# Attention inside a mixture-of-experts block: convolution as five shifted matmuls that accumulate in PSUM with the numerators

### What is the reference?

```
x = x + 0.5 * ffn(LN(x));  x = x + attn(LN(x));  x = x + 0.5 * ffn(LN(x))

def attn(h):                        # 8 heads of 16
    q, k, v, g = h@Wq.T, h@Wk.T, h@Wv.T, h@Wg.T
    q, k = rope(q), rope(k)
    num = scale * q @ (k.T @ v) + sum_s v         # per head
    den = scale * q @ sum_s k + S                 # S = 256
    o = num / den + conv5(v, lepe_w) + lepe_b     # depthwise over the tokens, zero padded
    return (o * g) @ Wo.T

def ffn(h):                         # 8 experts, top 1, hidden 512
    p = softmax(h @ Wr + br); e = argmax(p)
    return max(p) * (gelu(h @ W1[e] + b1[e]) @ W2[e] + b2[e])
```

### Which lines change?

The value projection and the convolution become one operation: five weights `convw[:, k] = Wv * tap k` are multiplied with the padded, transposed, normalized rows `xaT`, shifted by k - 2 tokens, and add up in one PSUM bank. The reciprocals now scale the queries, and the numerators accumulate on the same bank. The values are centred: the mean of the values enters through `vneg` into the key-value product and through `vbias` into the last product, from sums of the normalized rows (`means`). The norm ahead of attention goes in four units of 512 tokens, one for each unit, in place of two of 1024. The rotary sums of all units are on VectorE (before, two units' were on GpSimd), GpSimd forms `convw`, and the order of work on all engines is changed.

```diff
+        TURNED = [0, 2, 4, 5, 6, 7, 8, 10, 12]
+        BEFORE = {2: 0, 3: 0, 4: 1, 5: 1, 6: 3, 7: 5}
+        ROUTED = {1: 1, 2: 1, 3: 2, 4: 2, 5: 2, 6: 2, 7: 3}
+        def blocks_of(k):
+            return (k - 2) * 4 % GT if 2 <= k <= 5 else 0, 4 if 2 <= k <= 5 else GT
         def norm_bank(k, h):
-            return 6 + h if k == 0 else 5 + h if k == 2 else 5
...
-            def rotate(a):
-                pool.wait_ge(k_used, a + 1)
-                nc.gpsimd.tensor_tensor(kr[:], t3[:], t4[:], ALU.add).then_inc(kr_ready, 1)
-                pool.wait_ge(q_used, a + 1)
-                nc.gpsimd.tensor_tensor(qr[:, a % 2, :], t1[:], t2[:], ALU.add).then_inc(qr_ready, 1)
...
+            pool.wait_ge(attn_loaded, 64)
+            nc.gpsimd.tensor_tensor(convw[:], taps[:], wattn[:, 2, None, :].to_broadcast([P, TAPS, P]), ALU.mult).then_inc(convw_ready, 1)
             sort_back(0, 0)
             sort_back(0, 1)
-            rotate(2)
-            rotate(3)
             sort_out(1, 0)
             sort_out(1, 1)
...
+            def norm_attention(a):
+                sc.wait_ge(xn_turned, TURNED[NORM["a", a]] + 1)
+                for b in range(2):
+                    last = nc.scalar.activation(xaT[a][:, b, TAPS // 2:TAPS // 2 + SEQ], bank[5][:, b * SEQ:(b + 1) * SEQ], ACT.Copy,
+                                                accum_out=xsum[a][:, b:b + 1])
+                last.then_inc(xnT_ready, 1)
...
             def values(a):
                 sc.wait_ge(vrow_ready, a + 1)
+                if a:
+                    sc.wait_ge(kv_ready, a)
                 nc.scalar.copy(vrow[:, :, 0:P], bank[3][:].rearrange("p (t c) -> p t c", t=4)).then_inc(vrow_copied, 1)
-                sc.wait_ge(v_ready, a + 1)
-                if a > 1:
-                    sc.wait_ge(conv_done, a - 1)
-                for b in range(2):
-                    last = nc.scalar.activation(vpad[:, a % 2, b, 2:2 + SEQ], bank[4][:, b * SEQ:(b + 1) * SEQ], ACT.Copy,
-                                                accum_out=vsum[:, a % 2, b:b + 1])
-                last.then_inc(vpad_ready, 1)
-                sc.wait_ge(gate_ready, a + 1)
-                nc.scalar.copy(gate[:, a % 2, :], bank[1][:]).then_inc(gate_copied, 1)
-            def first_tap(a):
-                sc.wait_ge(vpad_ready, a + 1)
-                if a > 1:
-                    sc.wait_ge(gated_ready, a - 1)
-                nc.scalar.activation(local[:, a % 2, :, :], vpad[:, a % 2, :, 0:SEQ], ACT.Identity, scale=lepe[:, 0:1],
-                                     bias=lepe[:, TAPS:TAPS + 1]).then_inc(tap_ready, 1)
             def spread(a):
...
                 nc.scalar.copy(rspread[:], rden[:].rearrange("p t h -> p (t h)")[:, :, None].to_broadcast([P, 4 * HEADS, DK])
                                ).then_inc(rspread_ready, 1)
-            def numerators(a):
-                sc.wait_ge(num_ready, 2 * a + 2)
-                for b in range(2):
-                    last = nc.scalar.activation(num[:, b, :], bank[7][:, b * SEQ:(b + 1) * SEQ], ACT.Identity,
-                                                bias=vsum[:, a % 2, b:b + 1])
-                last.then_inc(num_copied, 1)
+            def gates(a):
+                sc.wait_ge(gate_ready, a + 1)
+                if a > 1:
+                    sc.wait_ge(gated_ready, a - 1)
+                nc.scalar.copy(gate[:, a % 2, :], bank[1][:]).then_inc(gate_copied, 1)
+            def means(a):
+                sc.wait_ge(means_ready, a + 1)
+                nc.scalar.activation(vneg[:, a % 2, :, :], bank[0][:, 0:2 * P].rearrange("p (b d) -> p b d", b=2), ACT.Copy,
+                                     scale=-1.0 / SEQ)
+                nc.scalar.activation(vbias[:, a % 2, :], bank[0][:, 2 * P:2 * P + 2], ACT.Identity, scale=1.0 / SEQ,
+                                     bias=lepe_b[:]).then_inc(means_copied, 1)
...
             experts(0)
+            norm_attention(1)
             values(0)
-            first_tap(0)
+            gates(0)
+            means(0)
             probability(0, 1)
             for a in range(4):
+                spread(a)
+                if a < 3:
+                    values(a + 1)
                 if a == 2:
+                    normalize(NORM[1, 0], 0)
+                if a < 3:
+                    gates(a + 1)
+                    means(a + 1)
+                if a < 2:
+                    deviations(NORM["a", a + 2])
+                    normalize(NORM["a", a + 2], 1)
+                    norm_attention(a + 2)
+                if a == 1:
                     deviations(NORM[1, 0])
-                    normalize(NORM[1, 0], 0)
+                if a == 2:
                     for h in range(2):
                         norm(NORM[1, 0], 0, h)
-                spread(a)
-                numerators(a)
-                if a < 3:
-                    values(a + 1)
-                if a == 0:
-                    deviations(NORM["a", 1])
-                    normalize(NORM["a", 1], 1)
-                    for h in range(2):
-                        norm(NORM["a", 1], 1, h)
-                if a < 3:
-                    first_tap(a + 1)
             experts(1)
...
-                    if f == 0 and s == 1:
-                        stats(NORM["a", 0], 0)
-                    if f == 0 and s == 2:
-                        normalize(NORM["a", 0], 0)
+                    if f == 0 and s in (1, 3):
+                        stats(NORM["a", s // 2], 0)
+                    if f == 0 and s in (2, 4):
+                        normalize(NORM["a", s // 2 - 1], 0)
...
-                if a < 2:
-                    v.wait_ge(q_used, a + 1)
-                    nc.vector.tensor_tensor(qr[:, a % 2, :], t1[:], t2[:], ALU.add).then_inc(qr_ready, 1)
+                v.wait_ge(q_used, a + 1)
+                nc.vector.tensor_tensor(qr[:, a % 2, :], t1[:], t2[:], ALU.add).then_inc(qr_ready, 1)
             def rope_k(a):
...
                     last = nc.vector.tensor_tensor(halves(t4[:], half), halves(bank[2][:], 1 - half),
                                                    sine[:, None, :, half, :].to_broadcast([P, 2, SEQ // DK, DK // 2]), ALU.mult)
                 last.then_inc(k_used, 1)
-                if a < 2:
-                    v.wait_ge(k_used, a + 1)
-                    nc.vector.tensor_tensor(kr[:], t3[:], t4[:], ALU.add).then_inc(kr_ready, 1)
-            def conv(a):
-                v.wait_ge(vpad_ready, a + 1)
-                v.wait_ge(tap_ready, a + 1)
-                for k in range(1, TAPS):
-                    last = nc.vector.scalar_tensor_tensor(out=local[:, a % 2, :, :], in0=vpad[:, a % 2, :, k:k + SEQ], scalar=lepe[:, k:k + 1],
-                                                          in1=local[:, a % 2, :, :], op0=ALU.mult, op1=ALU.add)
-                    if k < TAPS - 1:
-                        link(last)
-                last.then_inc(conv_done, 1)
+                v.wait_ge(k_used, a + 1)
+                if a:
+                    v.wait_ge(kv_ready, a)
+                nc.vector.tensor_tensor(kr[:], t3[:], t4[:], ALU.add).then_inc(kr_ready, 1)
             def mask_kv(a):
                 v.wait_ge(kv_ready, a + 1)
+                v.wait_ge(means_copied, a + 1)
+                kv = bank[6][:, 0:2 * (P + 1)].rearrange("p (b c) -> p b c", b=2)
                 for b in range(2):
-                    kv = bank[6][:, b * (P + 1):(b + 1) * (P + 1)]
-                    nc.vector.tensor_tensor(kvm[:, b, :], kv[:, 0:P], mask, ALU.mult)
-                    last = nc.vector.tensor_scalar(ksm[:, b, :], mask[:, 0:P:DK], kv[:, P:P + 1], None, ALU.mult)
-                last.then_inc(kvm_ready, 1)
+                    last = nc.vector.scalar_tensor_tensor(out=kvc[:, b, :], in0=vneg[:, a % 2, b, :], scalar=kv[:, b, P:P + 1],
+                                                          in1=kv[:, b, 0:P], op0=ALU.mult, op1=ALU.add)
+                link(last)
+                nc.vector.tensor_tensor(kvm[:], kvc[:], mask[:, None, :].to_broadcast([P, 2, P]), ALU.mult)
+                nc.vector.tensor_tensor(ksm[:], mask[:, None, 0:P:DK].to_broadcast([P, 2, HEADS]),
+                                        kv[:, :, P:P + 1].to_broadcast([P, 2, HEADS]), ALU.mult).then_inc(kvm_ready, 1)
             def invert(a):
...
                 link(nc.vector.tensor_scalar(den[:].rearrange("p t h -> p (t h)"), bank[6][:, 0:4 * HEADS], float(SEQ), None, ALU.add))
                 nc.vector.reciprocal(rden[:], den[:]).then_inc(rden_ready, 1)
-            def attend(a):
-                v.wait_ge(num_copied, a + 1)
+            def scale_q(a):
                 v.wait_ge(rdenT_ready, a + 1)
-                nc.vector.tensor_tensor(att[:], num[:], two(bank[6][:]), ALU.mult).then_inc(att_ready, 1)
-                v.wait_ge(att_ready, a + 1)
-                v.wait_ge(conv_done, a + 1)
-                link(nc.vector.tensor_tensor(att[:], att[:], local[:, a % 2, :, :], ALU.add))
```

(241 more changed lines are left out.)

38 lines of the change are left out of this document (16 added, 22 removed).

### What did one profiled run look like?

The page is one execution under the profiler, slowest core; times in us unless marked ns, Lnnn a source line. Parts: engine busy times, 40 slices in busy tenths (PEclk is TensorE's granted clock), DMA queues, the critical chain, the costliest instruction groups (busy, mean ns, idle before and its releaser), DMA issues. The chain is left out here.

```text
span 267.9 us, 6208 instructions
## 1 busy us (share of the span) xinstructions
PE 181.5 (68%) x2080; PEld 156.6 (58%) x2080; DVE 192.6 (72%) x506; ACT 126.3 (47%) x286; POOL 81.4 (30%) x79
## 2 busy tenths in 40 slices
PE   0251711999999948980796689643896989999100
PEld 0251510899999946750684488522796979999100
DVE  0978983578777795786869697875799676877431
ACT  2893601765666675652423241212844556666300
POOL 3014887500017200371021030660005600650271
PEclk9999999999999999998598866985899899999755
DMA  6999255588889901110000000416166659893152
GB/s 183 344 329 337 89 198 192 179 284 283 274 294 305 307 9 32 47 41 20 0 4 1 0 0 2 186 49 225 32 207 219 229 187 306 294 313 127 55 152 59
DMA packets 38330, 42.80 MB, mean 160 GB/s; under 512 B 3116, under 2 KB 30884, under 8 KB 38308
## 3 DMA queue, kind: packets, MB, share of 16 engines
q1 hardware_dynamic: 28112, 34.34, 37.4%
q0 software_dynamic: 2048, 4.20, 5.8%
q10 hardware_dynamic: 8148, 3.99, 5.3%
HBM read 12.51 MB, written 9.04 MB: 80 GB/s over the span
## 5 line engine op out<-in xcount | busy, mean ns | idle before, releaser
L343 POOL DMA_INDIRECT yback<-sorted_y,pos x32 | 32.5, 1017 | 86.3 <-DMA sorted_y<-ybuf 77.7
L333 POOL DMA_INDIRECT sorted_x<-xs,pos x32 | 36.6, 1143 | 44.3 <-issue 44.3
L408 ACT ACTIVATE act<-bank 128x512 f32<-128x512 f32 x60 | 35.8, 598 | 23.5 <-PE bank L935 14.6
L933 PE MATMUL bank<-ringT,ring 128*128 128x128 f16 x240 | 45.9, 227 | 0.0
L934 PE MATMUL bank<-ringT,ring 128*128 128x128 f16 x240 | 45.9, 227 | 0.0
L935 PE MATMUL bank<-ringT,ring 128*128 128x128 f16 x240 | 45.8, 227 | 0.0
L951 PE MATMUL bank<-ring,actl 128*128 128x128 f16 x240 | 43.9, 221 | 0.0
L949 PE MATMUL bank<-ring,acth 128*128 128x128 f16 x240 | 43.9, 221 | 0.0
L950 PE MATMUL bank<-ring,acth 128*128 128x128 f16 x240 | 43.8, 221 | 0.0
L666 DVE TENSOR_TENSOR actl<-act,acth 128x512 f16<-128x512 f32 x60 | 41.8, 696 | 2.1
L401 ACT COPY ringT<-bank 128x256 f16<-128x256 f16 x60 | 22.3, 371 | 41.1 <-PE bank L911 40.9
(11 more groups left out here) (118 smaller groups left out, 378.9 us busy)
## 6 DMA issues: line engine op xcount, KB each, us to landing
ring<-rows SPq DMA_DIRECT2D x40, 512.0 KB, 3.4
ringX<-sorted_x SPq DMA_DIRECT2D x20, 192.0 KB
sorted_y<-ybuf ACTq DMA_DIRECT2D x20, 192.0 KB, 2.8
w1f<-w_in SPq DMA_DIRECT2D x2, 1024.0 KB, 9.0
w2f<-w_in SPq DMA_DIRECT2D x4, 512.0 KB, 7.1
sorted_x<-zeros SPq DMA_DIRECT2D x2, 960.0 KB, 10.2
x<-x_in SPq DMA_DIRECT2D x2, 512.0 KB, 4.4
out<-x SPq DMA_DIRECT2D x8, 128.0 KB, 2.0
```

The costliest lines, as they stand in the source:

```text
L333: nc.gpsimd.indirect_dma_start(out=sorted_x, out_offset=bass.IndirectOffsetOnAxis(ap=pos[g][:, t:t + 1], axis=0), in_=xs[g][:, t, :], in_o ...
L343: nc.gpsimd.indirect_dma_start(out=yback[g][:, t, :], out_offset=None, in_=sorted_y[0:(g + 1) * GTILES * P, :], in_offset=bass.IndirectOff ...
L408: nc.scalar.activation(act[:, s % RING, :], bank[s % RING][:], ACT.Gelu, scale=1.0 / WSCALE).then_inc(gelu_ready, 1)
L933: nc.tensor.matmul(o, hi, xh, start=False, stop=False, skip_group_check=True)
```

### What were the times without the change?

| | |
|---|---|
| median of 3 runs | 269.2 us (268.42 to 269.62) |
| profiled execution, its own time | 269.75 us |
| its span in the trace | 267.9 us |
| busy over the span: TensorE, VectorE, ScalarE, GpSimd | 68%, 72%, 47%, 30% |
| granted TensorE clock, mean | 0.90 |
| stretch 114 to 182 us (attention): busy TensorE, VectorE, ScalarE, GpSimd | 45.13, 54.36, 21.10, 20.66 us |
| granted clock in that stretch | 0.81 |

### What did the forecast say?

Behind attention, the start of the second expert stage bounds the kernel, through scatters that follow the first group's positions. 269.2 + 7 (later positions) - 1.5 (easier second stage) gives about 274.7 us; predicted 274.5, range 266 to 281.

### What happened to the run time?

New time over old: 1.032, so slower.

| | before | changed |
|---|---|---|
| median | 268.8 us (4 runs) | 278.6 us (4 runs, 276.31 to 282.02) |
| ratio to before | 1 | 1.032, 95% interval 1.0287 to 1.036 |
| execution of the trace read here | 269.75 us, span 267.9 us | 278.33 us, span 276.5 us |
| positions of the first group written | 167.71 us | 178.42 us |
| TensorE's first turn (its first tiles) of the second expert stage | 183.94 us | 193.30 us |

The changed kernel is 3.2% slower, about 8.7 us.

A forecast was written before the change was run, and what follows sets the result against it.

The forecast's parts named there:

- That the scatters bound the start of the second expert stage: Behind attention: eight GpSimd scatters follow the first group's positions, then sorted rows load; the experts begin 16 us behind the positions.
- Attention of two units 6 us sooner: First two attention units, ahead of the first group's statistics: attention of both should end some 6 us sooner, at 143 us.
- 32 us from there to the positions: From two units' attention to the first group's positions: about 24 us VectorE work plus 8 us waits, positions at 175 us.
- 1 to 2 us given back by an easier second stage: Second expert stage, after the positions: easier, so it gives back 1 to 2 us, entered in the sum as 1.5.
- The sum: Whole kernel: 269.2 us plus 7 for later positions minus 1.5 given back, about 274.7 us; 274.5 us predicted.
- The strongest rival: Attention: lighter VectorE and full-clock TensorE remove most waits, output-projection wait shrinks; positions 4 us sooner, 265 us; faster given 0.2.

### Why was the prediction right, and where it was off?

**The main cause.** The change places the first group's expert positions late in the program order: the expert of each row is chosen after the third unit, and the rows are ranked and placed inside the fourth, where before all of it was done within the third. The scatters wait for them, and the second expert stage waits for the scatters. Positions moved from 167.71 to 178.42 us, the stage's first tiles on TensorE from 183.94 to 193.30 us, and the time by 8.7 us (ratio 1.032, interval 1.0287 to 1.036). With only this late choosing, ranking and placing made in the old kernel, it took 279.1 us (ratio 1.036) and had its positions at 178.21 us. With the group's norm, logits, choosing, ranking and placing all moved early in the changed kernel, its positions came at 171.14 us and the time fell to 273.3 us (ratio 1.017). So the late placing is shown both ways as the cause of the loss; undone, it gives back about half, and then the end of attention sets the rest.

**That the scatters bound the start of the second expert stage: right.** The forecast took 16 us from positions to first tile. It was 16.2 us before and 14.9 us changed, and TensorE was idle for the last 10.39 us of it. Attention ended at 183.6 us, hidden behind the scatters, as the forecast said.

**Attention of two units 6 us sooner: mis-sized.** The forecast said that the first two units would be done at 143 us. They were done at 146.1 us, 3.4 us sooner than before. In the second unit VectorE waited 3.0 us for the third unit's keys, which stand behind that unit's newly split norm, transposes and copy; the forecast named the split norm among the added work, but no wait behind it. All of the 3.4 us was used up before the statistics of the first group, which started at 149.7 us, as before.

**32 us from there to the positions: the sum right, its two parts off in opposite directions.** The forecast added 24 us of VectorE work and 8 us of waits. It was 178.4 - 146.1 = 32.3 us, but of 21.2 us of work and 10.3 us of waits, so that the sum fits so closely is partly luck. The waits were those that the forecast named: 2.9 us for the last unit's key-values, 3.5 us for the logits, 3.3 us for the turned reciprocals of two units. The 10.7 us by which the positions slipped, where 7 were forecast, come mostly from the earlier term: the first two units were 3.1 us behind the forecast.

**1 to 2 us given back by an easier second stage: about right in size, mostly in another place.** Positions slipped 10.7 us, the first tile 9.4 and the time 8.7. The 1.3 us between the first two is the eight scatters, ahead of the stage's first tile: from the first start to the last landing 11.1 us, before 12.4. Only the other 0.7 us was gained behind it.

**The sum.** 274.5 us was forecast, with 266 to 281; 278.6 us was measured. Of the 4 us between them, 3 come from the first two units.

**The strongest rival: half of its conditions came, not its effect.** It held that a lighter VectorE and a TensorE kept at full clock would remove most waits. In the 70 us around attention VectorE's work fell from 55.2 to 44.9 us and the granted clock rose from 0.79 to 0.88. But VectorE's waits rose from 15.5 to 26.4 us (112 to 190 us), and those on the output projection, which were to shrink, stayed (4.6 us before, 4.7 changed). The engines pass the reciprocals, the scaled queries, the key-values and the output to and fro, and VectorE stands still at each return.

**Where VectorE's saving went.** By the sums above, new waits matched it. With the positions early, the end of attention leads straight to the first tile, and it came at 187.9 us against 181.4 us before. Leaving four of five taps out as well did not move it (187.8 us, and 273.8 us in all): the first two units were 2.2 us ahead and the third gave it back, at a granted clock of 0.60 in 150 to 168 us, against 0.81 with all the taps. So what is left after the order, 1.7%, did not shrink without the taps, but as the clock fell with them, their own time is not ruled out as a part of it. Whether it is the waits of the new unit, the clock under them or the taps stays open. With the late order and four of five taps left out, the kernel took 276.8 us (ratio 1.022): at most a third of the loss came back. Also open: the order tried for the early positions put the norm's transposes and the logits ahead of the third unit's reciprocals, where VectorE then waited 6.56 us (1.40 us in the changed kernel); a better one was not tried.

The Trainium skill, page "Perfetto Trace Analysis", section "Identifying the Most-Contended Engine", advises to work first on the engine with the highest occupancy. That was VectorE before (72%), and a change that took 10 us off it didn't shorten the kernel; as the order changed with it, this doesn't test the advice by itself. The same page's section "Optimization Strategy" adds to look at that engine's gaps and what ends them; here those are VectorE's waits above, 10.3 us of them between the second unit's end and the positions, and the trace bears that out.

### What carries over to other kernels?

When work is reordered, find the result that the next stage waits for longest (here positions, 15 us of scatters and loads ahead of the first tile) and see where it lands in each engine's order before counting saved work: moving it one unit of attention later cost the old kernel 3.6% with all its work unchanged. Put the new order alone into the old kernel; in one run that shows what the order does without the new arithmetic. Ask what stands ready to fill the time that a busy engine saves: here about 10 us less work on VectorE came with 11 us more waiting.

### What did the hardware show beyond the forecast?

Less TensorE work came with a lower granted clock. With one tap of five, the stretch 115 to 185 us had 48.83 us of busy TensorE at a granted clock of 0.79; the changed kernel had 57.18 us at 0.88. Those are means over both levels. At the full level (2.4 GHz) an fp32 matmul of 128 x 512, which shows as two instructions, took 1.02 us, and at the lower (1.2 GHz) 2.05 us. In the run with early positions and one tap, TensorE was busy for only 0.85 us from 144 to 148 us, and from 148 to 164 us the granted clock was 0.50; with early positions and all five taps it was busy for all 4 us and kept the full clock there. The Trainium skill, page "TensorE: Matmul & The Clock Gate", section "The HAM clock gate (the "warmup" mystery)", has the same two levels, with the lower one for an idle array. The idle stretch ahead of the fall and the busier kernel's higher mean agree with that. But a stretch's busy share doesn't tell its clock: in those 16 us at the lower level TensorE was busy for 15.0, and in the kernel before, from 156 to 166 us, for all 10 at a granted clock of 0.51.
